# One of four weight-chunk loads issued by ScalarE instead of SyncE, behind its table load and a small copy

**Profiler page.** One profiled execution on the slowest core, in us unless ns is written; L12 is line 12 of the kernel. 1 busy time (PEld: TensorE's weight loads), 2 busy tenths in 40 slices (PEclk: granted clock), 3 DMA queues, 4 the chain that ended last, 5 costly groups with the idle time before them and its releaser, 6 DMA issues.

```text
span 87.6 us, 1719 instructions
## 1 busy us (share of the span) xinstructions
PE 84.0 (96%) x578; PEld 82.2 (94%) x578; DVE 53.2 (61%) x207; ACT 34.6 (40%) x98; POOL 24.5 (28%) x52
## 2 busy tenths in 40 slices
PE   6999999999999999999999999999999999999970
PEld 6978999999999999999999999999999999999950
DVE  0009899446556963248499368559549479618850
ACT  5076967755336731331343140407131316024230
POOL 7999032999650022504000200400110200000000
PEclk9999999999999999999999999999999999999999
DMA  2899999654242089900006503030003003000333
GB/s 23 325 355 365 393 405 378 199 141 167 85 143 72 6 289 245 163 13 0 0 0 137 223 7 120 4 120 0 0 0 127 0 4 120 0 0 0 120 120 120
DMA packets 7031, 10.92 MB, mean 125 GB/s; under 512 B 744, under 2 KB 4328, under 8 KB 7022
## 3 DMA queue, kind: packets, MB, share of 16 engines
q1 hardware_dynamic: 6878, 10.68, 37.6%
q10 hardware_dynamic: 144, 0.13, 0.4%
HBM read 7.70 MB, written 2.10 MB: 112 GB/s over the span
## 4 chain that ended last, share of the span: by engine, by line
PE 96%; DVE 0%; issue 0%
PE acc L407 48%; PE layer L501 10%; PE layer L407 7%; PE acc L466 6%; PE bank_x_u L616 4%; PE acc L476 4%; PE bank_x_u L407 3%; PE layer L440 3%; PE acc L568 2%; PE layer L395 1%; PE bank_gated L440 1%; PE bank_x_u L449 1%; PE bank_gated L395 1%; PE layer L601 1%; PE acc L574 1%; PE layer L512 1%
## 5 line engine op out<-in xcount | busy, mean ns | idle before, releaser
L407 PE MATMUL acc<-m_b,x_t 128*128 128x408 f32 x84 | 17.7, 354 | 0.0
L407 PEld LDWEIGHTS acc<-m_b,x_t 128*128 128x128 f32 x84 | 15.1, 188 | 0.0
L407 PE MATMUL acc<-m_a,x_t 128*128 128x256 f32 x84 | 12.1, 284 | 0.0
L407 PEld LDWEIGHTS acc<-m_a,x_t 128*128 128x128 f32 x84 | 11.1, 189 | 0.1
L893 DVE TENSOR_TENSOR cat_w_s<-cat_w_n,cat_w_s 128x512 fp32r<-128x512 f32 (+3 forms) x10 | 6.0, 634 | 7.0 <-ACT cat_w_s L740 7.0
L501 PE MATMUL layer<-m,x_t 128*128 128x168 f32 x64 | 10.3, 306 | 0.0
L341 POOL CAST m_b<-lora_g 128x64 fp32r<-128x64 f32 x8 | 1.9, 234 | 28.9 <-PE acc L407 28.9
L501 PEld LDWEIGHTS layer<-m,x_t 128*128 128x128 f32 x64 | 9.4, 190 | 0.1
L740 ACT ACTIVATE x_t<-x_f 128x512 fp32r<-128x512 f32 x8 | 5.1, 633 | 8.4 <-DVE x_f L983 8.2
L407 PE MATMUL acc<-cat_w_s 128*128 128x392 f32 (+1 forms) x48 | 8.2, 316 | 0.0
L407 PEld LDWEIGHTS acc<-cat_w_s 128*128 128x128 f32 x48 | 7.3, 188 | 0.0
(11 more groups left out here) (120 smaller groups left out, 165.2 us busy)
## 6 DMA issues: line engine op xcount, KB each, us to landing
x_t<-in_x_turned_dram SPq DMA_DIRECT2D x4, 512.0 KB, 3.7
cat_w_n<-in_cat_w_dram SPq DMA_DIRECT2D x4, 452.0 KB, 4.8
out_dram<-y SPq DMA_DIRECT2D x7, 256.0 KB, 2.0
w_cat_n<-in_w_cat_dram SPq DMA_DIRECT2D x4, 340.5 KB, 6.9
g_stack<-g SPq DMA_DIRECT2D x3, 196.0 KB, 4.6
cat_w_n<-in_cat_w_dram SPq DMA_DIRECT2D x1, 512.0 KB, 7.7
lora_a_g<-in_lora_a_dram SPq DMA_DIRECT2D x8, 64.0 KB, 2.0
exp_b_n<-in_exp_b_dram SPq DMA_DIRECT2D x1, 512.0 KB, 6.9
```

The costliest lines, as they stand in the source:

```text
L407: last = pe.matmul(dst, left[a], right[b], start=start and n == 0, stop=stop and n == 2, skip_group_check=True)
```

**Starting point.**

| | before |
|---|---|
| time, median of 3 (lowest to highest) | 89.64 us (89.18 to 89.91) |
| time of the profiled execution | 89.33 us |
| span in the trace of that execution | 87.6 us |
| granted TensorE clock | 0.998 |
| TensorE busy | 84.0 us (96%) |
| VectorE busy | 53.2 us (61%) |
| ScalarE busy | 34.6 us (40%) |
| GpSimd busy | 24.5 us (28%) |
| main DMA queue: packets, MB, share of 16 engines' span | 6878, 10.68, 37.6% |

**Reference program.**

```python
def ffn0(x): # top-1 of 8 experts, rank 16
    logits = einsum('bsd,ed->bse', x, route_w); v, i = top_k(logits, 1)
    wh = one_hot(i)*v [..., None] * einsum('bsd,erd->bser', x, A)
    return einsum('bser,eor->bso', wh, Bw)
def cond0(x): return x @ W0.T + bias + 0.5 * (x @ A0[label0]) @ B0.T
def cond1(x): return x @ W + (x @ A1[label1]) @ B1[label1]
def ffn1(x): # top-2 of 8 experts of a softmax, weights renormalised
    combine = renormalised top-2 of softmax(x @ W_router.T)
    return x @ W_base.T + b_base + 2 * einsum((x @ A_stack) * combine, B_stack)
x = x + ffn0(cond0(x))
x = x + ffn1(cond1(x))
```

**Patch.** SyncE no longer issues chunk 2 of `cat1_w1`. ScalarE does an `activation` with function Copy from a constant to a [128, 1] tile, before which its table load stands; it waits with a semaphore until this has finished, and issues chunk 2 on its own DMA queue. Then it goes on as before with the copy of chunk 0. The semaphore of the chunk, and who waits for it, are the same.

```diff
+        act_table = sb("act_table", [P, 1])
...
+        table_loaded = sem("table_loaded")
...
             load_cat1_w1(0)
             sp.dma_start(labels_n[0:1, :, :], labels.rearrange("(a l) b -> a l b", a=1)).then_inc(labels_in, 16)
-            for k in range(1, KC):
-                load_cat1_w1(k)
+            load_cat1_w1(1)
+            load_cat1_w1(3)
             for k in range(KC):
                 sp.dma_start(w0_cat0_n[:, k, :], w0_cat0[:, k, :]).then_inc(w0_cat0_in[k], 16)
...
+            act.activation(act_table[:, :], nc.const_aps.tensor(0.0, [P, 1]), ACT.Copy).then_inc(table_loaded, 1)
+            act.wait_ge(table_loaded, 1)
+            act.dma_start(cat1_w1_n[:, 2, 0:NFIRST], cat1_w1[:, 2, 0:NFIRST]).then_inc(cat1_w1_in[2], 16)
             high_first(0, 0, NFIRST)
             for k in range(1, KC):
                 high_first(k, NCAT if k == 2 else NB, NFIRST)
```

**After the run.** Change in run time: +0.70%.

| | before | after |
|---|---|---|
| time, median of 20 | 89.28 us | 90.10 us |
| ratio, 95% interval | | 1.0070 [1.0044, 1.0096] |
| profiled execution: time, span | 89.33, 87.6 us | 89.71, 87.9 us |
| TensorE, VectorE, ScalarE busy | 84.0, 53.2, 34.6 us | 84.3, 54.0, 34.7 us |

The change costs 0.7%, about 0.6 us. The ratio is taken from the fast runs alone and the medians from all 20 executions of each kernel, so the medians stand 0.82 us apart. The forecast was 89.9 us, within 1%.

A forecast was written before the change was run, and what follows sets the result against it. The prediction took TensorE to bound the kernel where the change acts (96% of the chain of waits). It summed 89.64 + 0.25 = 89.9 us, range 89.2 to 90.7, with chance 0.75 of within 1%.

The forecast's parts named there:

- a stall in the opening reaches the end: Opening: 96% of the chain of waits is TensorE work, so a TensorE stall there was forecast to reach the end.
- the added copy and the earlier issue of later loads: Opening: ScalarE's 0.6 us of copy and issue falls in idle time; SyncE's later loads issue 0.43 us earlier, saving nothing.
- ScalarE would issue near 2.3 us: Opening: table load ends at 2.02, tiny copy takes an estimated 0.2 us, so chunk 2 issues about when SyncE issued it.
- take half of the engines from chunk 1: Opening: chunk 1 lands 0.3 to 0.7 us later; less 0.3 us in hand, TensorE stalls 0 to 0.4 us.
- the 0.25 us of the sum: Whole kernel: the amount the forecast added to 89.64 us, beside a claimed TensorE stall of 0 to 0.4 us.
- more than 1 us in hand: Opening: chunk 2 landed at or before 7.36 us, its turn 12 weight loads after chunk 1's; landing earlier removes no wait.
- TensorE's own speed in the opening: Opening, follow-up rival: later TensorE clock rise from ScalarE work; ratio near 1.007, full-speed loads near 6.0 us, not 5.3; no chance given.

**Why the predicted time came near while the path was wrong.**

The main cause: chunk 2 is now the last of the four chunks to land instead of the third, at 8.92 us instead of 7.36, and the low part of its split by ScalarE and VectorE is ready at 10.36 us, while TensorE came for it at 9.93 in the kernel before. TensorE starts the products that need this part, its low products, at 10.41, 0.48 us later than before in the pair of traces (0.67 against a second trace of the kernel before), and everything behind shifts with it. The measured loss is 0.70% with an interval of 0.44 to 0.96%, 0.4 to 0.9 us. Two traces of the change show the same point within 0.01 us, with TensorE waiting for VectorE 0.20 and 0.30 us there.

Point by point:

- The forecast said that TensorE bounds the kernel and that a stall in the opening reaches the end. That holds. Over eight traces of five kernels, the change among them, the time less the start of TensorE's products with the low part of chunk 2 is 79.30 to 79.44 us, while that start ranges from 9.74 to 11.21.
- It said that the added copy and the earlier issue of later loads save or cost nothing. For the copy that holds: with the copy and the wait kept and all four loads issued by SyncE in the old order, the ratio was 0.9973 [0.9937, 1.0010]. The earlier issue was not tried alone. And it said that ScalarE would issue near 2.3 us; the trace shows 2.28.
- It said that chunk 2, on its own queue, would take half of the engines from chunk 1, so that chunk 1 would land 0.3 to 0.7 us late and stall TensorE 0 to 0.4 us. This step failed. The second queue moved nothing between 2.3 and 5.5 us. ScalarE's copy of chunk 1 began at 5.4 and 5.9 us in two traces of the change and at 5.8 and 5.2 in two of the kernel before, and TensorE waited for chunk 1 in none of them. That the forecast of 89.9 us came near the measured 90.1 us was luck, twice over: the stall arose at another place, and it was larger than the 0.25 us of the sum (about 0.6 us, 0.4 to 0.9 by the interval), while the sum started from 89.64 us, a median of three executions, where twenty give 89.28.
- It said that chunk 2 had more than 1 us in hand. That was about right, 1.1 us (low part ready at 8.80, needed at 9.93). What was missed is that the change could take more than this: it gave chunk 2 the last place. I took "issued at the same time" for "landing at the same time", while SyncE's third transfer had been replaced by chunk 3, which was ahead of it and landed at 8.5 us. Chunk 3 gained nothing by that: as the fourth it had landed at 8.5 us too.

Order or second queue? With the order 0, 1, 3, 2 all on SyncE and no ScalarE part the ratios were 1.0118 [1.0064, 1.0171] and 1.0067 [1.0033, 1.0101], those of the change 1.0070 [1.0044, 1.0096] and 1.0091 [1.0050, 1.0133]. So the order is enough to explain the loss, within the intervals. Chunk 2 landed at 8.60 and 8.80 us then, at 8.92 and 8.93 in the change: the second queue may have added 0.1 to 0.3 us of lateness, which two traces each do not settle. It is not harmless by itself: with chunk 3 on ScalarE's queue and the order kept, chunk 2 landed at 9.20 us from SyncE's own queue, and the ratio was 1.0048 [1.0016, 1.0080]. With chunk 2 put still later, behind a w0_cat0 chunk on SyncE, it landed at 9.72 and the ratio rose to 1.0112 [1.0073, 1.0151].

A rival was TensorE's own speed in the opening. The weight loads of chunk 0 begin slow, at 337 ns, and become 190 ns ones from 5.36 us in the trace before, and only after 6 us in that of the change. The traces do not show why: the granted clock reads 1.00 in every stretch of the opening. That makes TensorE 0.28 us later at chunk 1 (7.06 against 6.78). The two traces show it so:

```profile
5.00 0.34 PEld L466 LDWEIGHTS acc<-cat_w_n 128*128 128x128 f32 x1
5.36 0.41 PEld L466 LDWEIGHTS acc<-cat_w_n 128*128 128x128 f32 x2
```

```profile
5.32 0.34 PEld L468 LDWEIGHTS acc<-cat_w_n 128*128 128x128 f32 x1
...
6.07 0.19 PEld L468 LDWEIGHTS acc<-cat_w_n 128*128 128x128 f32 x1
```

In the change this was time that would have been waited anyway. Where nothing of chunk 2 is waited for, TensorE starts its low products 3.15 us after it starts chunk 1, in three traces. So it would have come at 10.21 us in the first trace of the change and at 10.02 in the second, which reached chunk 1 0.19 us sooner; both started at the same point, 10.41 and 10.42, which is 0.05 us behind the ready low part. The slow loads alone would have cost 0.28 and 0.09 us against the first trace of the kernel before, and the late chunk raises that to 0.48 and 0.49. Where chunk 2 is not quite late enough the slow loads set the point: with the order 0, 1, 3, 2 on SyncE one execution had the low part at 10.04 but TensorE only at 10.50. How long the slow loads last varies by execution, and with the copy alone, where they lasted to 6.0 us in the one trace, the ratio of 0.9973 shows no loss.

What stays open: whether the moment at which the weight loads become fast has anything to do with the order of the DMAs (5.2 and 5.4 us in two traces of the kernel before, 6.0 with the copy alone, 5.7 to 6.8 in six traces with chunk 2 late, but 5.2 in a seventh, in which SyncE also waited for chunk 1); why the second queue moves nothing for 3.2 us after its issue; and whether chunk 2 would be in time if w0_cat0 stood back. For the last, SyncE was made to wait for chunk 1 before issuing w0_cat0. That took 90.94 us (1.0123 [1.0063, 1.0183]); in its trace the later loads were waited for further on, and the question was left unanswered.

The Trainium skill, page "DMA: Bandwidth & Descriptors", section "Issuing engines are not separate DMA queues", says that transfers of all issuing engines run on the same 16 DMA engines and that issuing from several saves only issue time. The traces agree: SyncE's later loads were issued 0.47 us sooner (w0_cat0 from 2.43 us instead of 2.90), and from 2.0 to 8.6 us the core took 336 GB/s against 338 before; chunk 2 issued as ScalarE's first instruction, beside chunk 0, delayed TensorE's start on chunk 0 from 4.41 to 5.35 us. The same page, section "Queues, rings and completion order", says that each DMA engine takes turns between its queues. From 5.5 to 8.6 us the trace shows both (55.1% and 41.5% of the engines' time), but from 2.3 to 5.5 us only SyncE's; there the measurement decides, and the forecast, which had chunk 2 share with chunk 1 from its issue on, was wrong.

**What to carry to other kernels.**

Follow a load to the last engine that prepares its data, not to its first reader: in the kernel before TensorE read the unsplit part of chunk 2 at 8.7 us, but its split part, ready 1.44 us behind the landing, was what TensorE waited for once the chunk came late. When a transfer is moved to another queue, write down the new order in which the transfers can land, since one that takes its place may go first. The two queues shared the same engines here (55.1% and 41.5% of their time); so where issue time itself is not waited for, issuing in the order of need on one queue is the safer choice: both ways of giving one chunk to ScalarE behind its table load cost 0.5 to 0.9%.

**What the runs showed of the hardware that was not expected.**

A DMA issued on ScalarE's queue at 2.28 us, when SyncE had issued three 452 KB transfers, moved its first packet only at 5.6 to 5.7 us, in all four traces of kernels that did so. It did so also where SyncE issued nothing more until 8.36 us. Issued at 0.76 us, beside the first of the three, its first packet moved at 2.1 us, and it shared from there on.

With the second queue at work, the third of SyncE's transfers landed 6.5, 6.7 and 7.2 us after its issue at 1.96, against 5.4 to 5.6 in two traces of the kernel before and one with all chunks on SyncE. A chunk has landed when the last of its 16 completions has come, and one can be far behind the others: those of chunk 3 in the change came from 6.02 to 8.50 us, those of chunk 0 from 3.68 to 4.26. The landing of a chunk also varies by execution with no edit that touches it: chunk 1 landed at 5.8 us and at 5.2 in two traces of the kernel before (5.79 and 5.21 as starts of its copy), and at 7.2 with the copy alone, where TensorE waited 1.0 us for its split and the execution took 90.47 us.
